# The second mixture in 24 two-lane blocks of 64 rows instead of 31 blocks of 128 rows

**Trace summary.** One profiled execution on the slowest core, in us unless ns is written; L12 is line 12 of the kernel. 1 busy time (PEld: TensorE's weight loads), 2 busy tenths in 40 slices (PEclk: granted clock), 3 DMA queues, 4 the chain that ended last, 5 costly groups with the idle time before them and its releaser, 6 DMA issues.

```text
span 1385.4 us, 35675 instructions
## 1 busy us (share of the span) xinstructions
PE 1111.1 (80%) x14151; PEld 733.5 (53%) x14152; DVE 641.8 (46%) x2224; ACT 374.5 (27%) x1198; POOL 203.8 (15%) x375
## 2 busy tenths in 40 slices
PE   3887777778787777862999999998477767897897
PEld 2576777777677777631444444443233333465653
DVE  5655555555545555356222222226768866421235
ACT  2322222222222222110222222220077830133320
POOL 0000000000000000000111111106422200022222
PEclk7755555555555555565999999999789989999998
DMA  7000000000000000113444562725300040187543
GB/s 204 15 3 3 3 3 3 3 3 3 3 4 3 3 3 3 48 61 120 176 136 136 182 215 88 284 103 153 89 1 0 0 153 23 60 260 247 184 129 115
DMA packets 38811, 111.68 MB, mean 81 GB/s; under 512 B 6485, under 2 KB 6869, under 8 KB 35990
## 3 DMA queue, kind: packets, MB, share of 16 engines
q1 hardware_dynamic: 17366, 56.29, 12.0%
q0 software_dynamic: 10080, 33.04, 8.2%
q10 hardware_dynamic: 11232, 20.45, 4.0%
HBM read 82.99 MB, written 26.77 MB: 79 GB/s over the span
## 4 chain that ended last, share of the span: by engine, by line
PE 53%; DVE 20%; issue 13%; ACT 7%; DMA 4%; SPq 1%; POOL 1%; POOLq 0%; DVEq 0%; ACTq 0%; PEld 0%; PEldq 0%
PE bank L1295 15%; PE bank L1158 9%; PE bank L1310 7%; PE bank L1179 4%; DMA work<-hid_d,tli 3%; PE bank L1229 2%; PE bank L1246 2%; PE bank L1282 2%; PE bank L1169 2%; DVE xres L786 2%; DVE encloc L506 2%; PE bank L1135 2%; ACT prob L977 2%; ACT pact L1051 2%; ACT tg L980 2%
## 5 line engine op out<-in xcount | busy, mean ns | idle before, releaser
L1295 PE MATMUL bank<-region,work 128*128 x624 | 235.5, 522 | 4.0 <-POOLq L890 4.0
L1295 PEld LDWEIGHTS bank<-region,work 128*128 128x128 f32 x624 | 116.2, 196 | 81.3 <-issue 73.6
L1158 PE MATMUL bank<-va,th 128*16 128x2 f32 x4096 | 126.4, 167 | 21.0 <-ACT th L975 21.0
L1158 PEld LDWEIGHTS bank<-va,th 128*16 128x16 f32 x4096 | 119.3, 103 | 39.5 <-ACT th L975 38.0
L748 DVE SCALAR_TENSOR_TENSOR ga<-gth,bank 128x256 f32<-128x256 f32 (+1 forms) x78 | 28.7, 368 | 238.6 <-ACT gth L1018 238.6
L894 POOL DMA_INDIRECT work<-hid_d,tli x78 | 74.1, 950 | 419.3 <-PE bank L1282 226.7
L1135 PE MATMUL bank<-al,region 128*128 128x16 f16 x2080 | 115.8, 175 | 19.8 <-DVE al L553 18.9
L1310 PE MATMUL bank<-region,zT 128*128 x250 | 121.1, 597 | 1.2 <-DVE zT L755 1.2
L1135 PEld LDWEIGHTS bank<-al,region 128*128 128x128 f16 x2080 | 105.5, 104 | 29.1 <-DVE al L553 27.3
L1137 PE MATMUL bank<-al,region 128*128 128x16 f16 x2080 | 106.7, 174 | 0.0
L1137 PEld LDWEIGHTS bank<-al,region 128*128 128x128 f16 x2080 | 102.2, 104 | 0.0
(11 more groups left out here) (244 smaller groups left out, 1618.3 us busy)
## 6 DMA issues: line engine op xcount, KB each, us to landing
y_d<-work ACTq DMA_DIRECT2D x78, 256.0 KB, 2.1
region<-in_w SPq DMA_DIRECT2D x16, 1024.0 KB, 5.3
region<-in_w SPq DMA_DIRECT2D x32, 512.0 KB, 5.3
hid_d<-hid SPq DMA_DIRECT2D x16, 256.0 KB, 3.9
region<-in_w SPq DMA_DIRECT2D x16, 256.0 KB, 4.8
region<-in_s SPq DMA_DIRECT2D x3, 1024.0 KB, 4.8
xres<-in_x SPq DMA_DIRECT2D x8, 256.0 KB, 4.1
region<-comb_d SPq DMA_DIRECT2D x2, 1024.0 KB, 10.5
```

Of the source, the lines that this page charges most:

```text
L1158: ins = t.matmul(EB[0:B, 2 * u:2 * u + 2], th[:, u * B:(u + 1) * B], va2[:, :], start=False, stop=(u == NU - 1))
L1295: ins = t.matmul(bank[2 + b.par][x * TG:(x + 1) * TG, 0:2 * I], xgT[b.par][:, c, x * TG:(x + 1) * TG], up[:, bass.ds(at[x], 1), c, :].rear ...
```

**Old kernel.**

| | before |
|---|---|
| median of 3 runs | 1385.16 us (1384.78 to 1385.4) |
| the profiled execution's own time | 1387.18 us |
| span of the profiled execution | 1385.4 us |
| TensorE matmul, share of the span | 80% |
| VectorE / ScalarE / GpSimd | 46% / 27% / 15% |
| up matmuls of the second mixture, first and last start | 1206.1 and 1328.4 us |
| stretch 1230 to 1260 us: PE, DVE, ACT busy; DMA | 26.41, 6.93, 11.70 us; 250 GB/s |
| stretch 1260 to 1290 us: PE, DVE, ACT busy; DMA | 24.54, 5.20, 8.82 us; 236 GB/s |
| stretch 1290 to 1320 us: PE, DVE, ACT busy; DMA | 27.28, 7.31, 11.91 us; 169 GB/s |

**Task.**

```python
x2 = x.reshape(-1, 512)                               # 1024 tokens
gu_s = x2 @ shared_w_gate_up.T
g_s, u_s = jnp.split(gu_s, 2, axis=-1)
shared_out = jax.nn.silu(g_s) * u_s @ shared_w_down.T
probs = jax.nn.softmax(x2 @ gate_w.T, axis=-1)        # 16 experts
topk_vals, topk_idx = jax.lax.top_k(probs, 2)
topk_vals = topk_vals / jnp.sum(topk_vals, axis=-1, keepdims=True)
combine = jnp.sum(jax.nn.one_hot(topk_idx, 16) * topk_vals[..., None], axis=1)
gu = jnp.einsum('th,eih->eti', x2, w_gate_up)         # 512 -> 2 x 128 for each expert
g, u = jnp.split(gu, 2, axis=-1)
out_e = jnp.einsum('eti,ehi->eth', jax.nn.silu(g) * u, w_down)
moe_out = jnp.einsum('eth,te->th', out_e, combine)
return moe_out + shared_out
```

**Patch.** The second mixture takes blocks of two lanes of 64 rows, each lane with an expert of its own, and rounds each expert up to 64 rows; 24 blocks cover the worst routing. The lower lane reads its weights from the ring; the upper lane's weights are copied from the ring to a buffer of their own, the up weights by VectorE in four chunks, the down weights by ScalarE. SyncE now waits for each expert's weights to land before it issues the next ones once slots are reused. The hardware loops over blocks in both mixtures become straight code. The first mixture keeps blocks of 128 rows.

```diff
-MOES = [Moe("f0", 256, 4, 1, 0, 3), Moe("f1", 128, 2, 2, 8, 4)]
+MOES = [Moe("f0", 256, 4, 1, 0, 3, 1), Moe("f1", 128, 2, 2, 8, 4, 2)]
...
+        lane = cwh[:, :, :, :].rearrange("p k j n -> p (k j n)").bitcast(F32)
+        lane_up = lane[:, 0:HC * 256].rearrange("p (c n) -> p c n", c=HC)
+        lane_down = lane[:, HC * 256:HC * 256 + 512]
...
-                for r in range(mo.R, E):
-                    landed(r - mo.R + 1)
-                    weights(r)
-                for r in range(E - mo.R + 1, E):
-                    landed(r)
+                if mo.NS == 2:
+                    for r in range(1, mo.R):
+                        landed(r)
+                    for r in range(mo.R, E):
+                        weights(r)
+                        landed(r)
...
+                def copy_up(n):
+                    at = v.value_load(slot[0:1, 2 * n + 1:2 * n + 2], min_val=0, max_val=mo.R)
+                    v.wait_ge(q("w_use"), n + 1)
+                    for c in range(HC):
+                        if n > 0:
+                            v.wait_ge(s["lane_used"], HC * (n - 1) + c + 1)
+                        v.tensor_copy(lane_up[:, c, :], wexp[m][0][:, bass.ds(at, 1), c, :].rearrange("p x n -> p (x n)")).then_inc(s["lane_up_rdy"], 1)
+
                 def step(b, first=False):
                     if not first:
                         outer(b.next(-1))
+                    if mo.NS == 2 and b.n + 1 < mo.NB:
+                        copy_up(b.n + 1)
                     inner(b)
...
+                def copy_down(n):
+                    at = c.value_load(slot[0:1, 2 * n + 1:2 * n + 2], min_val=0, max_val=mo.R)
+                    c.wait_ge(q("w_use"), n + 1)
+                    c.wait_ge(q("o_mm"), n + 4)
+                    c.copy(lane_down, wexp[m][1][:, bass.ds(at, 1), 0, :].rearrange("p x n -> p (x n)")).then_inc(s["lane_down_rdy"], 1)
...
                     if not first:
                         out_(b.next(-1))
+                    if mo.NS == 2:
+                        copy_down(b.n)
...
                     for c in range(HC):
-                        for x in range(NS):
-                            ins = t.matmul(bank[2 + b.par][x * TG:(x + 1) * TG, 0:2 * I], xgT[b.par][:, c, x * TG:(x + 1) * TG],
-                                           up[:, bass.ds(at[x], 1), c, :].rearrange("p x n -> p (x n)"), start=(c == 0), stop=(c == HC - 1))
-                    ins.then_inc(q("h_mm"), 1)
+                        ins = t.matmul(bank[2 + b.par][0:mo.TG, 0:2 * I], xgT[b.par][:, c, 0:mo.TG],
+                                       up[:, bass.ds(at, 1), c, :].rearrange("p x n -> p (x n)"), start=(c == 0), stop=(c == HC - 1))
+                        if mo.NS == 2:
+                            t.wait_ge(s["lane_up_rdy"], HC * b.n + c + 1)
+                            ins = t.matmul(bank[2 + b.par][mo.TG:P, 0:2 * I], xgT[b.par][:, c, mo.TG:P], lane_up[:, c, :],
+                                           start=(c == 0), stop=(c == HC - 1))
+                            ins.then_inc(s["lane_used"], 1)
...
                     for c in range(IC):
-                        for x in range(NS):
-                            ins = t.matmul(bank[5][x * TG:(x + 1) * TG, :], zT[b.par][:, c, x * TG:(x + 1) * TG],
-                                           down[:, bass.ds(at[x], 1), c, :].rearrange("p x n -> p (x n)"), start=(c == 0), stop=(c == IC - 1))
+                        ins = t.matmul(bank[5][0:mo.TG, :], zT[b.par][:, c, 0:mo.TG],
+                                       down[:, bass.ds(at, 1), c, :].rearrange("p x n -> p (x n)"), start=(c == 0), stop=(c == IC - 1))
+                        if mo.NS == 2:
+                            t.wait_ge(s["lane_down_rdy"], b.n + 1)
+                            ins = t.matmul(bank[5][mo.TG:P, :], zT[b.par][:, c, mo.TG:P], lane_down, start=(c == 0), stop=(c == IC - 1))
                     ins.then_inc(q("o_mm"), 1)
...
-                with t.Fori(0, mo.loops) as j:
-                    for c_ in range(1, 5):
-                        step(Turn(j, c_))
-                for n in mo.tail:
+                for n in range(1, NB):
                     step(Turn(0, n), last=n == NB - 1)
```

More of the change, by code:

```diff
@@ L34 @@
 EPS = 1e-5
-TG = P
-NS = P // TG
 PSCALE = 1024.0
@@ L42, with __init__ @@
 class Moe:
-    def __init__(self, tag, inter, top, shared, early, slots):
+    def __init__(self, tag, inter, top, shared, early, slots, lanes):
         self.tag, self.I, self.K, self.shared = tag, inter, top, shared
@@ L49, in __init__ @@
         self.IC = inter // P
-        self.NB = -(-(NTOK * top // TG + E - 1) // NS)
-        self.loops = (self.NB - 3) // 4
-        self.tail = range(4 * self.loops + 1, self.NB)
+        self.NS, self.TG = lanes, P // lanes
+        self.NB = -(-(NTOK * top // self.TG + E - 1) // lanes)
 class Turn:
@@ L248, in build @@
         wk = sb("wk", [P, NT, KM])
-        NBH = NS * NBM
+        NBH = max(mo.NS * mo.NB for mo in MOES)
         ne = sb("ne", [P, E])
@@ L301, in build @@
         yg_mm yg_rdy y_mm x1_rdy out_done st_rdy stat_rdy
-        qk_rdy v_rdy as_mm  smx_rdy am_rdy aexp_rdy at_mm aT_rdy ao_mm ao_used attb_mm att_x exp_in""".split()
+        qk_rdy v_rdy as_mm  smx_rdy am_rdy aexp_rdy at_mm aT_rdy ao_mm ao_used attb_mm att_x exp_in
+        lane_used lane_up_rdy lane_down_rdy""".split()
         for mo in MOES:
-            names += [f"{mo.tag}_{n}" for n in """hid_st logit_mm  act_done route_oh pos_mm  place_rdy low_rdy hot_mm w_ok w_use
+            names += [f"{mo.tag}_{n}" for n in """hid_st logit_mm  act_done route_oh pos_mm  low_rdy hot_mm w_ok w_use
             list_rdy eb_rdy w_in0 w_in1 w_in2 w_in3 xg_in0 xg_in1 xt_mm xt_rdy h_mm th_rdy  z_rdy zt_mm zt_rdy o_mm ob_rdy ob_st0 ob_st1
-            sw_in sh_mm sh_th sh_z sh_zt sh_ztr sh_o sh_x yg_in0 yg_in1 yg_in2 yg_in3 yg_in4 yg_in5 yg_used""".split() if n != f"w_in{mo.R}"]
+            sw_in sh_mm sh_th sh_z sh_zt sh_ztr sh_o sh_x yg_in0 yg_in1 yg_in2 yg_in3 yg_in4 yg_in5 yg_used""".split() if n != f"w_in{mo.R}" and not (n == "h_mm" and mo.NS == 2)]
         s = {n: sem(n) for n in names}
@@ L380, in mixture @@
                     weights(r)
-                for r in range(mo.R, E):
-                    landed(r - mo.R + 1)
-                    weights(r)
-                for r in range(E - mo.R + 1, E):
-                    landed(r)
+                if mo.NS == 2:
[4 more added lines that the diff above has]
+                        landed(r)
+                else:
+                    for r in range(mo.R, E):
+                        landed(r - mo.R + 1)
+                        weights(r)
+                    for r in range(E - mo.R + 1, E):
+                        landed(r)
             mixture(0)
@@ L661, in route @@
                 link(v.tensor_tensor(count[:, :], cum[:, NT - 1, :], tot[:, NT - 1, :], ALU.add))
-                link(v.tensor_scalar(nblk_i[:, :], count[:, :], float(TG - 1), None, ALU.add))
-                link(v.tensor_scalar(nblk_j[:, :], nblk_i[:, :], TG.bit_length() - 1, None, ALU.arith_shift_right))
+                link(v.tensor_scalar(nblk_i[:, :], count[:, :], float(mo.TG - 1), None, ALU.add))
+                link(v.tensor_scalar(nblk_j[:, :], nblk_i[:, :], mo.TG.bit_length() - 1, None, ALU.arith_shift_right))
                 link(v.tensor_copy(nblk[:, :], nblk_j[:, :]))
@@ L669, in route @@
                 link(v.tensor_tensor(bend[:, :], bstart[:, :], nblk[:, :], ALU.add))
+                NS = mo.NS
                 NH = NS * NB
@@ L703, in route @@
                 shared_step(m, 2)
-                link(v.scalar_tensor_tensor(place[:, :, :], bstart[:, :].unsqueeze(1).broadcast_to([P, NT, E]), float(TG),
+                link(v.scalar_tensor_tensor(place[:, :, :], bstart[:, :].unsqueeze(1).broadcast_to([P, NT, E]), float(mo.TG),
                                             cum[:, :, :], ALU.mult, ALU.add))
@@ L716, in route @@
                 v.tensor_copy(slow[:, 0:NK], slow_i[:, 0:NK])
-                v.tensor_copy(shigh[:, 0:NK], shigh_i[:, 0:NK]).then_inc(q("place_rdy"), 1)
-                v.wait_ge(q("place_rdy"), 1)
+                link(v.tensor_copy(shigh[:, 0:NK], shigh_i[:, 0:NK]))
                 shared_step(m, 3)
@@ L759, in step @@
                         outer(b.next(-1))
+                    if mo.NS == 2 and b.n + 1 < mo.NB:
+                        copy_up(b.n + 1)
                     inner(b)
+                if mo.NS == 2:
+                    v.wait_ge(q("eb_rdy"), 1)
+                    copy_up(0)
                 step(Turn(0, 0), first=True)
-                with v.Fori(0, mo.loops) as j:
-                    for c_ in range(1, 5):
-                        step(Turn(j, c_))
-                for n in mo.tail:
+                for n in range(1, mo.NB):
                     step(Turn(0, n))
@@ L1016, in inner @@
                 def inner(b):
-                    c.wait_ge(q("h_mm"), b.n + 1)
+                    if mo.NS == 2:
```

(42 more changed lines are left out.)

**After the run.** Change in run time: -0.24%.

The changed kernel takes 1383.27 us, median of 17 runs (1379.8 to 1387.43), beside 1386.60 us for the kernel before in runs between them; the ratio is 0.9976, 95% interval [0.9965, 0.9987]. That is 3.3 us faster, where 16 were forecast.

What follows compares the result with a forecast made beforehand. TensorE was taken to pace the second mixture's expert blocks while data is there. Blocks 18 us less, waits 2 us more, 16 us less in sum: 1369 us, with 1354 to 1390 to hold it 8 times in 10.

Steps and rivals of the forecast that it cites:

- Two lanes cost one block: Second mixture's blocks: two 64-row matmuls on separate column halves run side by side, one block's 3.3 us plus 0.2 us.
- 3.5 us a two-lane block against 3.3, 18 us less: Second mixture's blocks: 24 x 3.5 = 84 us in place of 31 x 3.3 = 102 us.
- The copies lie beside TensorE: Upper lane's weight copies: VectorE at most 1.7 us, ScalarE 0.59 us a block, fitting those engines' idle time.
- I keep the 22 us of transfer waits and add 2 us: Second mixture's blocks: transfer waits stay at 22 us, plus 2 us for late weights and the loading order.
- One expert at a time: Second mixture's load queue: one expert loads at a time once slots recycle, all 16 still to come; within the 2 us added.
- The first mixture's loops: nothing: First mixture: it only loses its hardware loops, at a cost or gain of nothing.
- the strongest rival: Second mixture's blocks: lanes run in turn, 6.1 us a block, 146 us against 124, kernel 1407 us; slower given 0.21.

**Why the prediction was wrong: the blocks became cheaper, and the weights came no sooner.**

The main cause: the changed SyncE order loads one expert at a time, so the weights, not TensorE, set the pace of the blocks, and most of what the seven saved blocks were worth turned into waiting. Of the 121.0 us of the blocks, 78.15 are eleven load steps of 7.10 us, each a transfer, its landing and SyncE's next issue. With one wait moved, so that the next expert's load is issued before the last one's landing is awaited, the same two-lane kernel takes 1370.43 us in place of 1383.27.

| order of the loads | 31 blocks of 128 rows, ratio to before | 24 two-lane blocks, ratio to before |
|---|---|---|
| as before the change | 1 | not tried |
| one expert in flight | 0.9992 [0.9977, 1.0008] | 0.9976 [0.9965, 0.9987] (the change) |
| two in flight | 0.9923 [0.9899, 0.9947] | 0.9877 [0.9856, 0.9899] |
| no loads after the fourth expert | 0.9905 [0.9885, 0.9925] | 0.9788 [0.9771, 0.9804] |

Read across, the lanes are worth some 3 us with one expert in flight (1386.24 and 1383.27 us, the intervals overlap), 6.5 us with two (1376.95 and 1370.43) and 15.4 us with no loads to wait for (1373.36 and 1357.97): the less the weights hold the blocks, the more the saved blocks show.

- **Two lanes cost one block: right.** It was read from the attention's narrow matmuls, which overlap in the profile. Overlap alone does not show it, as matmuls of one lane overlap too (0.38 us long, one every 0.21 us); the pace does, sixteen starts in 0.57 us. After, the two lanes' matmuls start within 0.01 us of each other, pairs every 0.21 us. The Trainium skill's page "TensorEngine Tiling (Array Packing)", section "Tiling Modes", says that different tiles can run their loads and matmuls in parallel; the trace agrees, with that 0.01 us.
- **3.5 us a two-lane block against 3.3, 18 us less: nearly right.** Without the stream of weights a block takes 3.62 us against 3.34, and the two kernels are 15.4 us apart (1357.97 and 1373.36).
- **The copies lie beside TensorE: right where weights are there.** VectorE's copy took 0.30 us, ScalarE's 0.62 us, and the 3.62 us of a block without a stream of weights hold them all.
- **"I keep the 22 us of transfer waits and add 2 us": the step that failed.** The blocks ran from 1209.4 to 1330.37 us, 121.0 us; less 24 x 3.62 = 86.9 that leaves 34 us of waits. Before it was 125.7 - 31 x 3.34 = 22 us. The waits grew by 12 us and not by 2. They were taken as a sum fixed by the transfers, beside the blocks. But they are what is left when 16 experts come at the pace that the loads, SyncE's notes to GpSimd that they landed, and the free slots allow: every 6.68 us before, 7.10 us after, and 5.92 us with two in flight. A block saved under such a pace is in large part waited away again.
- **The 34 us are not all idle time.** After waits TensorE also ran slower: from 1304 to 1307.3 us it was busy for 1.09 of 3.3 us, and from 1307.3 to 1312.7 us its granted clock was 0.50, the lower level of 1.2 GHz, with pairs of matmuls every 0.43 us in place of 0.21. Over the blocks the granted clock was 0.95 before and 0.90 after, and 1.00 over the 19 and 20 blocks counted without a stream of weights. Going by these means, the clock can hold up to some 6 of the 12 us (an estimate: 0.10 x 121.0 less 0.05 x 125.7). The prediction had no term for it.
- **One expert at a time was named, and not priced.** The prediction said that the queue loads one expert at a time. The chain of before has a load of 4.73 us; with SyncE's own steps from landing to next transfer, some 2 us in the trace after, that is a pace of 6.7 us (an estimate; 7.10 measured), and the twelve experts that come after the ring is full, at such a pace, are a bound. After, SyncE waited 61.7 us for landings (4.9 before) and 2.0 us for finished blocks (46.8 before). The Trainium skill's page "DMA: Bandwidth & Descriptors", section "Rules for kernel authors", advises to issue a DMA early and to wait on its semaphore late; the runs agree, by the 13 us between one and two experts in flight.
- **Why the order did no harm without lanes.** With one expert in flight the kernel with 31 blocks took 1386.24 us, as before. The old order had a fault of its own: its note that an expert had landed stood in the queue behind a wait for a free slot, and came 4.0 to 10.8 us after the landing for 13 experts; GpSimd waited 48.8 us for notes. With one in flight the notes were prompt and the loads slower, and the time stayed the same. With two in flight the notes came at most 3.3 us late, where the trace has the landing, and the 31 blocks took 1376.95 us. So of the 17 us between the kernel before and the lanes with two in flight, some 10.5 are the order's and some 6.5 the lanes'. That the latter's 1370.43 us lies near the forecast 1369 is therefore luck: its sum had 18 us of lanes, 2 us of waits against them and no gain from the order.
- **The first mixture's loops: nothing, as said.** Its transposes run from 649.6 to 916.5 us before and from 650.7 to 917.4 us after.

That the lanes would run in turn (the strongest rival, 1407 us) was not so. Open: what of the last 12.5 us between two in flight and no stream (1370.43 and 1357.97) a ring with more slots would give; SyncE still waited 32.0 us for slots there. It was not tried. Nor was the old order with lanes: as the code reads, a block with two experts could need an expert whose note that order gives only once an earlier block's down matmuls are done, and TensorE takes those behind this block's up matmuls.

**What to carry to other kernels.**

Before you price a saving of blocks, ask what would set the pace if the blocks were free: here leaving the loads out, in both kernels, split 15 us of blocks from the waits that hid them. In a ring of slots with one queue for "wait for a free slot", "load" and "tell that it landed", the order of these three is a price of its own: look at who waits for the note, and whether the load behind it had long landed. Take waits as the remainder under a supply's pace, not as a sum that stays when the work shrinks.

**What the runs showed of the hardware.**

- DMA that looked near full was not. From 1222 to 1290 us the kernel before moved 248 GB/s at a busy share of 0.76; with the same blocks and only the order of loads changed it moved 277 GB/s at 0.84.
- Two matmuls of 64 rows on the two halves of the columns, writing different partitions of one PSUM bank, start within 0.01 us and do not slow each other: pairs came every 0.21 us, eight of them in 1.88 us, where eight matmuls of 128 rows took 1.90 us.
- Between one expert's landing and the start of the next transfer on the chain SyncE spent some 2 us on register reads, semaphores and issues (1262.91 to 1265.01 us), against 4.3 to 6.5 us of transfer: with one load in flight that is over a quarter of the step.
- A wait cost more than its own length here: after the last wait for weights, with TensorE busy for 1.09 of 3.3 us, the next block ran at a granted clock of 0.50 and its pairs of matmuls came every 0.43 us in place of 0.21.
